# A decoder block on one core: unread matrix products, two normalisations moved to another engine, an earlier start of the retention

**Profile.** How to read it: one execution, slowest core, us unless ns; L and a number is a source line. 1 busy time by engine, 2 the same in 40 slices (tenths; PEclk the granted TensorE clock), 3 DMA queues, 4 the chain that set the end, 5 groups by cost and what they waited for, 6 DMA issues and landing times.

```text
span 286.8 us, 4584 instructions
## 1 busy us (share of the span) xinstructions
PE 222.5 (78%) x1291; PEld 159.1 (55%) x1299; DVE 232.3 (81%) x582; ACT 155.7 (54%) x373; POOL 187.6 (65%) x248
## 2 busy tenths in 40 slices
PE   0578059998999999998649998897959587697462
PEld 0434055556999998987316765545636253354351
DVE  4587999997878999997847989989845898888953
ACT  1278637866454543454321545370462977679764
POOL 7040007986888888894699999899998359601110
PEclk9999775999999999999989999998897979789868
DMA  7581000000000000000000000000000000000011
GB/s 197 152 230 38 0 2 0 0 2 2 0 3 0 2 0 1 2 2 19 10 9 13 22 15 18 11 0 0 0 1 0 3 0 0 1 29 29 19 38 37
DMA packets 10864, 6.53 MB, mean 23 GB/s; under 512 B 2236, under 2 KB 10198, under 8 KB 10840
## 3 DMA queue, kind: packets, MB, share of 16 engines
q1 hardware_dynamic: 10840, 6.24, 7.9%
HBM read 5.19 MB, written 1.05 MB: 22 GB/s over the span
## 4 chain that ended last, share of the span: by engine, by line
PE 50%; DVE 19%; POOL 14%; issue 9%; ACT 5%; SPq 2%; DMA 1%; POOLq 0%; DVEq 0%; ACTq 0%
PE bank L1326 6%; PE bank L1207 5%; PE bank L1256 5%; PE bank L1269 5%; PE bank L1228 5%; POOL zv L410 4%; POOL bcs L424 3%; PE bank L1335 3%; PE bank L1169 2%; PE bank L1387 2%; POOL zv L399 2%; POOL bcs L440 2%; PE bank L1238 2%; DVE rotT L1082 1%; DVE hm L1091 1%
## 5 line engine op out<-in xcount | busy, mean ns | idle before, releaser
L1326 PE MATMUL bank<-zv,upper 128*128 128x512 f32 x64 | 33.6, 640 | 9.6 <-POOL zv L410 9.6
L410 POOL TENSOR_TENSOR zv<-zv 128x512 f32<-128x512 f32 x32 | 39.6, 1259 | 1.3
L334 POOL TENSOR_TENSOR kq<-rotT,hb_col 64x1024 f32<-64x1024 f32 x16 | 30.5, 1909 | 4.4 <-DVE dcoef L964 1.8
L1024 DVE TENSOR_TENSOR zv<-bank,zv 128x512 f32<-128x512 f32 x32 | 21.6, 687 | 10.2 <-PE bank L1326 9.5
L1326 PEld LDWEIGHTS bank<-zv,upper 128*128 128x128 f32 x64 | 11.5, 193 | 22.3 <-POOL zv L410 17.3
L447 POOL TENSOR_SCALAR hdq<-hm,wsc 128x1 f32<-128x1 f32 x16 | 4.6, 288 | 29.1 <-DVE hm L1094 29.1
L949 DVE TENSOR_TENSOR kq<-bank,rotT 64x512 f32<-64x512 f32 x32 | 21.9, 685 | 1.9 <-PE bank L1228 1.4
L1335 PEld LDWEIGHTS bank<-ident,zv 128*128 128x128 f32 x128 | 19.0, 215 | 7.8 <-issue 7.8
L564 ACT ACTIVATE dec<-bank 128x512 f32<-128x512 f32 x16 | 9.6, 598 | 25.1 <-PE bank L1240 25.1
L315 POOL TENSOR_TENSOR rt<-bcn,feat 128x128 f32<-128x128 f32 x16 | 7.5, 470 | 22.5 <-DVE dotq L898 22.5
L1387 PE MATMUL bank<-vc,w 128*128 128x512 f32 x32 | 19.5, 706 | 1.5 <-ACT vc L640 1.4
(11 more groups left out here) (249 smaller groups left out, 678.4 us busy)
## 6 DMA issues: line engine op xcount, KB each, us to landing
x<-in_x_dram SPq DMA_DIRECT2D x4, 256.0 KB, 3.8
hbs_row<-in_ctxT_dram SPq DMA_DIRECT2D x16, 64.0 KB, 1.9
out_dram<-xo SPq DMA_DIRECT2D x8, 128.0 KB, 1.8
w<-in_w_dram SPq DMA_DIRECT2D x2, 256.0 KB, 3.1
hb_row<-in_hb_row_dram SPq DMA_DIRECT2D x1, 260.0 KB
hbs_row<-in_hbs_row_dram SPq DMA_DIRECT2D x1, 260.0 KB
w_big<-in_w_big_dram SPq DMA_DIRECT2D x1, 256.0 KB
w_q<-in_w_q_dram SPq DMA_DIRECT2D x1, 256.0 KB, 3.0
```

The lines of the kernel that those rows point to most:

```text
L334: gp.tensor_tensor(kq[rows, :, n % 2, :].rearrange("p (k h) s -> p k h s", k=2), rotT[rows, :, n, :].unsqueeze(2).broadcast_to([D - 2 * RO ...
L410: gp.tensor_tensor(outer[:, n % 2, half_, :].rearrange("p r (h e) -> p r h e", e=XE), keys[:, half_].unsqueeze(3).broadcast_to([128, XE // ...
L1024: ve.tensor_tensor(prod[:, half_, :].rearrange("p r (h e) -> p r h e", e=XE), bank[4 + 2 * (n % 2) + i][:, :].rearrange("p (r h e) -> p r ...
L1326: pe.matmul(bank[4 + 2 * (n % 2) + i][:, :], upper[:, :], half_.rearrange("p r d -> p (r d)"), start=True, stop=True).then_inc(s["csum_psu ...
```

**Starting point.**

| what | before |
|---|---|
| median of 3 runs | 288.16 us (288.15 to 290.92) |
| profiled execution | 288.63 us, span 286.8 us |
| busy, share of the span | PE 78%, PEld 55%, DVE 81%, ACT 54%, POOL 65% |
| mean granted TensorE clock | 0.925 of full speed |
| granted clock 30 to 40 us, 40 to 45 us, 45 to 60 us | 0.66, 0.72, 0.87 |
| POOL busy from 150 to 220 us | 67.9 of 70 us |
| DVE busy from 170 to 190 us | 19.0 of 20 us |
| share of the chain that ended last | PE 50%, DVE 19%, POOL 14%, issue 9%, ACT 5% |

**Task.**

```python
x = x + attn(layernorm(x))             # scan with decay; y = rmsnorm(y) * silu(z), then an output projection
x = x + retention(layernorm(x), ctx)   # q, k (xpos), v; sim = q k^T * decay; groupnorm(sim v) * silu(gate), projected
x = x + ffn(layernorm(x))

def act_quant(x):
    scale = 127.0 / clip(max(abs(x), axis=-1), 1e-05)
    return clip(round(x * scale), -128, 127) / scale

def ffn(x):
    h = act_quant(x) @ ternary(w1).T
    h = silu(depthwise_conv1d(h, conv_w, conv_b))
    return act_quant(h) @ ternary(w2).T
```

**Patch.** Two runs of matmuls whose products nobody reads (`keep_awake`) are added on TensorE, one behind the angle product and one behind the shift product. The third norm and the first rounding of quads 0 and 1 go from GpSimd to ScalarE; GpSimd keeps the power for their factor, at steps 8 and 12 of the retention loop, and adds one small product. The first query, key and value products of the retention, their rotation and the transposes ahead of them go into the last two steps of the core loop (a copy of the second norm gets another place in memory for that); GpSimd's two factors go behind the first outer product, and VectorE's last four first sums go behind the first query products.

```diff
@@ gpsimd
             gp.wait_ge(s["vc_ready"], 2 * B)
-            second_factor(NQ - 2)
-            y_factor(NQ - 1)
...
+            def third_factor(g):
+                quad = slice(QUAD * g, QUAD * g + QUAD)
+                gp.wait_ge(s["ln3_rstd"], g + 1)
+                gp.tensor_tensor(rstd[:, 2, quad], nwt[:, g % 2], nwt[:, 3], ALU.pow).then_inc(s["ln3_pow"], 1)
+                gp.wait_ge(s["ln3_pow"], g + 1)
+                if g < 2:
+                    gp.tensor_tensor(nmr3[:, quad], mv[:, 2, quad, 0], rstd[:, 2, quad], ALU.mult).then_inc(s["nmr3_ready"], 1)
             def third_norm(g):
-                gp.wait_ge(s["ln3_rstd"], g + 1)
...
+                third_factor(g)
                 due(gp, s["xr_ready"], QUAD * (g - 1))
                 for b in range(QUAD):
                     n = QUAD * g + b
                     gp.tensor_scalar(x3[:, g % 2, b, :], x[:, n, :], mv[:, 2, n, 0:1], rstd[:, 2, n:n + 1],
-                                     ALU.subtract, ALU.mult).then_inc(s["x3_ready"], 1)
-            def quantised(g):
+                                     ALU.add, ALU.mult).then_inc(s["x3_ready"], 1)
+            def rounded_up(g):
                 gp.wait_ge(s["qs_ready"], g + 1)
...
                     gp.tensor_scalar(xr[:, g % 2, b, :], x3[:, g % 2, b, :], qs[:, n:n + 1], MAGIC, ALU.mult, ALU.add)\
                         .then_inc(s["xr_ready"], 1)
+            def quantised(g):
...
                 if n == 0:
+                    y_factor(NQ - 1)
+                    second_factor(NQ - 2)
+                if n == 2:
                     second_factor(NQ - 1)
                     stream_bias(0)
                 if b == 1 and g + 1 < NQ:
                     stream_bias(g + 1)
-                if b == 1 and g >= 3:
+                if b == 0 and g >= 2:
+                    third_factor(g - 2)
+                if b == 0 and g >= 3:
                     quantised(g - 3)
-                if b == 2 and g >= 2:
-                    third_norm(g - 2)
             quantised(1)
             third_norm(2)
+            rounded_up(2)
             quantised(2)
...
                 if n == 2:
+                    rounded_up(3)
                     quantised(3)
@@ scalar
+            def third_norm(g):
+                act.wait_ge(s["nmr3_ready"], g + 1)
+                for b in range(QUAD):
+                    n = QUAD * g + b
+                    act.activation(x3[:, g % 2, b, :], x[:, n, :], ACT.Identity, scale=rstd[:, 2, n:n + 1],
+                                   bias=nmr3[:, n:n + 1]).then_inc(s["x3_ready"], 1)
+            def rounded_up(g):
+                act.wait_ge(s["qs_ready"], g + 1)
+                act.wait_ge(s["x3_ready"], QUAD * g + QUAD)
+                for b in range(QUAD):
+                    n = QUAD * g + b
+                    act.activation(xr[:, g % 2, b, :], x3[:, g % 2, b, :], ACT.Identity, scale=qs[:, n:n + 1],
+                                   bias=eps[:, 2:3]).then_inc(s["xr_ready"], 1)
...
+                if n == B - 1:
+                    xn2T_copy(0)
                 if 1 <= n <= B:
                     y_squares(n - 1)
...
-                if 11 <= n < 11 + QUAD:
-                    xn2(n - 11)
-                if n == B - 1:
-                    act.wait_ge(s["gram_psum"], B)
-                    xn2T_copy(0)
+                if 11 <= n < 13:
+                    xn2(2 * n - 22)
+                    xn2(2 * n - 21)
...
+                if b == 1 and g >= 2:
+                    third_norm(g - 2)
+                if b == 3 and g >= 2:
+                    rounded_up(g - 2)
@@ vector
-            for n in range(B + 3):
+            for n in range(B + 1):
...
+                if n == B:
+                    xpos(0)
                 if 1 <= n <= B:
                     gated_values(n - 1)
...
-                if n >= B and n < B + 2:
-                    xpos(n - B)
-                if n == B + 2:
-                    for m in range(B - QUAD, B):
-                        first_sum(m)
-                    second_moments(NQ - 1)
+                if n == B:
+                    xpos(1)
...
                 query_products(n)
+                if n == 0:
+                    for m in range(B - QUAD, B):
+                        first_sum(m)
+                    second_moments(NQ - 1)
@@ tensor
             pe.matmul(bank[1][:, :], upper[:, :], bcs[:, :, CG:CG + ROT], start=True, stop=True).then_inc(s["ang_psum"], 1)
+            keep_awake(0, 26)
             pe.wait_ge(s["cos_ready"], 1)
...
             pe.matmul(bank[1][:, 0:B * H], shift[:, :], sg[4][...], start=True, stop=True).then_inc(s["shift_psum"], 1)
+            pe.wait_ge(s["bc_sq"], 2 * B)
+            keep_awake(3, 9)
             pe.wait_ge(s["cumb_ready"], 1)
...
             for n in range(B + 3):
+                if n == B - 1:
+                    pe.wait_ge(s["kq_ready"], 2 * B)
+                    xn2_turned(0)
                 if n < B:
                     gram(n)
...
-                if n == B - 1:
-                    xn2_turned(0)
                 if 1 <= n <= B:
                     weighted_values(n - 1)
-                if n == B:
+                if n == B - 1:
                     pe.wait_ge(s["wv_ready"], 1)
                     qkv(0)
+                if n == B:
                     qkv(1)
```

More of the change, by code:

```diff
@@ L133, in bass_decoder_block @@
         nw2 = sb("nw2", [128, B])
+        nmr3 = sb("nmr3", [128, 2 * QUAD])
         eps = sb("eps", [128, 7])
@@ L173, in bass_decoder_block @@
         gate = kq[:, 0:2].rearrange("p i b s -> p i (b s)")
-        xnT2 = kq[:, 3:5]
+        xnT2 = [kq[:, 3:5, 2:4, :], kq[:, 3:5, 0:2, :]]
         hro = kq[:, 5:7].rearrange("p i b s -> p i (b s)")
@@ L194, in bass_decoder_block @@
             ln2_var ln3_pow ln3_rstd ln_mv ln_stats ln_std mb_ready mb_t memset_done nm_ready
[L195 to L202, removed]
+            nmr3_ready nmr_ready nwx_set o_kept o_psum outer_ready pad_set part_ready pr_abs
+            pr_ready prod_ready q_psum q_small qk_ready qk_t qs_ready ret_kept ret_psum rg_ready
+            rotT_psum rotT_ready rot_cos rot_ready rot_sin rr_ready rrs_ready rsd_ready rsq_ready
+            shift_psum sin_ready small sp_abs sp_exp sp_u stored tern_t tp_tanh val_ready vc_ready
+            w0_loaded w1_loaded w2_loaded w_abs w_sum w_tern wgt_ready wme_ready wout_ready wv_ready
+            wv_sum x1_ready x2_ready x3_ready xb_ready xdT_psum xdT_ready xd_ready xn2T_kept
+            xn2T_psum xn2_ready xnT_psum xnT_ready xn_ready xo_psum xo_ready xr_ready y_psum y_ready
+            y_sq ygT_psum ygT_ready yg_ready yr_ready yv_ready zv_ready
         """.split()
@@ L413, in outer_product @@
                         .then_inc(s["outer_ready"], 1)
+            def third_factor(g):
[5 more added lines that the diff above has]
+                    gp.tensor_tensor(nmr3[:, quad], mv[:, 2, quad, 0], rstd[:, 2, quad], ALU.mult).then_inc(s["nmr3_ready"], 1)
             def third_norm(g):
-                gp.wait_ge(s["ln3_rstd"], g + 1)
-                gp.wait_ge(s["memset_done"], 3)
-                gp.tensor_tensor(rstd[:, 2, QUAD * g:QUAD * g + QUAD], nwt[:, g % 2], nwt[:, 3], ALU.pow).then_inc(s["ln3_pow"], 1)
-                gp.wait_ge(s["ln3_pow"], g + 1)
+                third_factor(g)
                 due(gp, s["xr_ready"], QUAD * (g - 1))
@@ L602, in xn2T_copy @@
                 due(act, s["q_psum"], QUAD * (g - 1))
-                act.activation(xnT2[:, g % 2].rearrange("p b s -> p (b s)"), bank[0][:, :], ACT.Copy).then_inc(s["xn2T_kept"], 1)
+                act.activation(xnT2[g % 2], bank[0][:, :].rearrange("p (i j s) -> p i j s", i=2, j=2), ACT.Copy).then_inc(s["xn2T_kept"], 1)
             def gate_silu(g):
@@ L1059, in third_moments @@
                 ve.wait_ge(s["small"], count[0])
-                ve.tensor_scalar(mv[:, 2, quad, 0], ma[:, 0, quad], 0.5, None, ALU.mult).then_inc(s["small"], 1)
+                ve.tensor_scalar(mv[:, 2, quad, 0], ma[:, 0, quad], -0.5, None, ALU.mult).then_inc(s["small"], 1)
                 ve.scalar_tensor_tensor(out=ma[:, 3, quad], in0=ma[:, 1, quad], scalar=D / 4.0, in1=ma[:, 1, quad],
@@ L1302, in gate_product @@
                 due(pe, s["x2_ready"], g - 1)
-                pe.matmul(bank[0][:, :], w_q[:, D:2 * D], xnT2[:, g % 2].rearrange("p b s -> p (b s)"), start=True, stop=True)\
+                pe.matmul(bank[0][:, :], w_q[:, D:2 * D], xnT2[g % 2], start=True, stop=True)\
                     .then_inc(s["gate_psum"], 1)
@@ L1311, in qkv @@
                 bk = bank[2 + n % 2]
-                pe.matmul(bk[:, 0:D], xnT2[:, g % 2, b, :], w_q[:, 0:D], start=True, stop=True).then_inc(s["q_psum"], 1)
+                pe.matmul(bk[:, 0:D], xnT2[g % 2][:, b // 2, b % 2, :], w_q[:, 0:D], start=True, stop=True).then_inc(s["q_psum"], 1)
                 pe.wait_ge(s_ctx[b], 16 * g + 16)
```

**Effect.** Run time went up by 0.82%.

The changed kernel takes 291.04 us (median of 20 runs, 289.43 to 292.64). The kernel before, timed beside it in 20 runs, ranged from 287.92 to 291.72 us, median 290.62. By the medians of all runs the change costs 0.4 us; over the undisturbed runs alone the ratio is 1.0082 (95% interval 1.0058 to 1.0107), about 2.4 us on 288 us. Either way the kernel did not become faster.

The account below looks back on a forecast made before the run. Each of three stretches had its own limit: TensorE's low clock, waits on GpSimd, then GpSimd's pacing and stalls. 288.2 - 1.5 - 4 + 2.5 = 285.2 us, put at 284.9 us for shorter VectorE work; range 280.5 to 289.5 us.

Parts of the forecast that it names:

- The cost of the third norm's move: Second half of the retention loop: two GpSimd stalls of 7 to 9 us outweigh 10.9 us of work taken away, +2.5 us.
- The fill: Start of the retention loop: steps 0 and 1 start before GpSimd's statistics wait, power and bias, about 4 us earlier, -4 us.
- The unread products: Projection loop: TensorE's first two pairs of matmuls take about 1 us each, 1.8 us saved, most of it kept, -1.5 us.
- The shorter VectorE work beside an idle GpSimd: Contended VectorE work gets shorter while GpSimd idles, lowering the forecast from 285.2 to 284.9 us.
- The strongest way to the other side: Retention loop: two stalls drain GpSimd, TensorE and VectorE, 4 us apiece; VectorE pacing swallows the fill's gain; 291.5 us.

**Why the prediction was wrong.**

The main cause that the kernel did not become faster is the place of one small instruction. GpSimd's power for the third norm (1.02 us) was put at steps 8 and 12 of the 16 steps of the retention loop, where its operand, VectorE's third moments, comes from the end of the same step on VectorE. GpSimd works in program order, so it waited 7.07 and 7.66 us there with the next outer products behind it, and then VectorE and TensorE waited for those. With the power back at steps 10 and 14 and ScalarE's norm one step later, ahead of its logarithm, the same change takes 0.9708 of the time before instead of 1.0082: 3.7% of 288 us, about 10.8 us (9.2 to 12.3), hang on the place. One half of the quantisation goes a step later with it in that kernel, which was not tried apart. The reverse holds too, with nothing else touched: putting only the power early into the kernel before made two waits of 7.07 us and made it slower by 2.4%, 7.0 us (4.6 to 9.3). ScalarE's part has to be placed as well: with the power late but ScalarE's norm behind its logarithm, VectorE waited 4.19 and 5.84 us for the norm, and the ratio was 0.9983.

The forecast was 284.9 us with a range of 280.5 to 289.5 us; the measured median is 291.04 us. The sum started from 288.2 us, the median of three runs; in 20 runs beside the changed kernel the same kernel had a median of 290.62 us, so up to 2.4 us of the 6.1 us lie in that base and the rest in the terms. Point by point:

- **The cost of the third norm's move, forecast at +2.5 us, is the term that broke the sum.** The mechanism was forecast: two waits of 7 to 9 us on GpSimd that outweigh the 10.9 us of work taken from it. The size was wrong, for two reasons. The forecast's own figures do not give it: two waits of 7 to 9 us are 14 to 18 us, which less 10.9 us leaves 3.1 to 7.1 us. And it charged GpSimd's delay alone and put the refill of the other engines at nothing. With norm, power and rounding back on GpSimd the kernel took 0.9867 of the time before, so the move as made cost 1.0082 - 0.9867 = 2.15%, about 6.2 us (3.9 to 8.5 by the two intervals). GpSimd's own delay did come out at 2.5 us: its outer product was 1.76 us ahead of the kernel before at step 8 and 0.71 us behind at step 15. That is in part luck. Between these two points GpSimd's idle time grew by 13.9 us and its busy time fell by 11.4 us, but only 9.1 us of the moved work had stood there; the rest is mostly other work that became shorter. TensorE's sums of step 15 came 5.5 us late where GpSimd was 0.7 us late. After the second wait three outer products came 3.0 us apart, but TensorE's sums of steps 13, 14 and 15 began at 209.50, 215.41 and 220.33 us. The sums of step 13 and the reduction behind them took 3.78 and 1.63 us, against 1.88 and 1.05 us at step 14; ahead of the sums of step 15 the transposes of the quantised quad and the group norm's means followed in series, which in the kernel before ran while TensorE had to wait for GpSimd anyway. The sums behind the first wait took 3.74 us. Both slow sums ran at the lower of TensorE's two clocks: the granted clock was 1.00 from 196 to 203.4 us and 0.55 from 203.4 to 210 us, where TensorE had been idle for 8.40 us.
- **The fill, the earlier start of the loop, forecast at -4 us, carried about half of that in the trace.** The second sum on TensorE did come 4.7 us earlier, but the forecast took that for the gain of the loop. The power and the bias that had stood ahead of it (1.02 and 1.27 us) were put one step behind, on the same engine that paces the loop; from step 3 on the lead was 1.9 us. GpSimd's waits in the fill fell from 3.87 + 1.95 us to 1.74 + 2.24 us, that is by 1.84 us, and that idle time is what the pacing engine gained. By the times, fill and unread products together, without the norm's move, gave 0.9867 (0.9792 to 0.9942), 1.7 to 6.0 us, too wide to place the fill more closely; the trace of that kernel has the outer product of step 3 earlier by 1.6 us and a span shorter by 2.0 us, and it is the slowest of that kernel's four runs.
- **The unread products, forecast at -1.5 us, gave nothing that shows.** They held the granted clock at 1.00 from 30 to 60 us and made the second pair of projection matmuls take 1.02 us instead of 1.91 us, but taking them out left the ratio at 1.0079 against 1.0082, known to about 1.4 us. The trace is finer: GpSimd left the loop at 64.34 us with them, at 64.21 us without them and at 64.08 us in the kernel before. VectorE (14.6 us of 15) and GpSimd (13.4 us of 15) were the limit; the prediction itself named GpSimd's rotation as a feeder of that loop and still counted most of the gain.
- **The shorter VectorE work beside an idle GpSimd, put at 0.3 us, was seen.** One addition of 128 x 4 in the third moments took 1.12 us beside a working GpSimd before and 0.16 us beside the waiting one. VectorE's busy time fell from 232.3 to 230.8 us; what that was worth in time is not shown.
- **The strongest way to the other side was named with 291.5 us**: two waits that drain the pipeline at 4 us apiece, and a fill whose gain is swallowed. The drained pipeline is what happened: the two waits that the early power alone made in the kernel before cost 7.0 us, near the 8 us. The fill was not swallowed, and how 291.5 us adds up from these terms was not said, so that it lies close to 291.04 us is in part luck. Slower by over 1%, which had the chance 0.13, did not come; by the ratio the outcome lies within 1%, which had 0.35.

That GpSimd cannot pass over a waiting instruction is also stated by the Trainium skill: "PSUM — Partial Sum Buffer", section "Engine vs sequencer instructions", calls the queues of ScalarE, VectorE and GpSimd strictly first in, first out. The trace agrees: the outer product of step 9 needed nothing from the power, and VectorE and ScalarE had made its operands by 176.0 us, yet it began at 181.40 us, 1.25 us after the power did, behind 7.07 us of waiting.

For the shorter VectorE work the Trainium skill gives a reason in "SBUF — State Buffer", section "SBUF: two separate sides": a VectorE operation with two inputs in SBUF and a GpSimd operation that reads SBUF exclude each other for a whole instruction. The 1.12 us against 0.16 us agree with that, and the slow addition ended at 183.83 us, where GpSimd's outer product ended at 183.81 us; no run here isolates it.

Part of the loss came back in the tail. VectorE's second sum of the third quad began 3.7 us later than before (226.88 against 223.19 us), the span grew by 1.7 us. One part of that return can be read off: the third norm of the last quad took 1.75 us on GpSimd instead of 3.15 us.

**What to carry to other kernels.**

Work taken off a busy engine can lose all of its gain if what stays there has to wait (1.0082 instead of 0.9708 here): before a remainder is placed in a loop, ask at which step of the producer its operand is ready, and leave it as many steps behind as the engines run apart (here two). When one engine's wait drains the others, count the refill on every engine with its woven work, not only the waiting engine's own delay. And an earlier start or a faster feed is worth the idle time that the pacing engine loses, not the lead of the first product.

**What the runs showed of the hardware.**

On GpSimd the time of an operation of one size depends on its arithmetic. The first fence has all tensor-scalar operations on 128 x 128 of third norm and quantisation in the kernel before (busy us, mean ns), the second those of the third norm in the changed kernel; there the mean is stored with its sign turned and added.

```profile
L424 POOL TENSOR_SCALAR bcs<-x,mv,rstd 128x128 f32<-128x128 f32 x16 | 13.6, 862 | 0.4
L440 POOL TENSOR_SCALAR bcs<-bcs,dq 128x128 f32<-128x128 f32 x16 | 12.5, 792 | 0.0
L434 POOL TENSOR_SCALAR bcs<-bcs,qs 128x128 f32<-128x128 f32 x16 | 6.1, 397 | 3.3 <-DVE qs L1075 3.3
```

```profile
L428 POOL TENSOR_SCALAR bcs<-x,mv,rstd 128x128 f32<-128x128 f32 x8 | 4.0, 510 | 0.2
```

Subtract and multiply takes 862 and 792 ns, multiply and add 397 ns, and add and multiply 510 ns for the same work as the 862 ns. Two comparisons show that this is not other work beside it. In the kernel with third norm and rounding back on GpSimd the mean is subtracted again, and the norm of the last quad, at the same place and beside the same VectorE operations, takes 3.17 us (first line) instead of the changed kernel's 1.75 us (second line).

```profile
238.99 3.17 POOL L426 TENSOR_SCALAR bcs<-x,mv,rstd 128x128 f32<-128x128 f32 x4
```

```profile
244.19 1.75 POOL L428 TENSOR_SCALAR bcs<-x,mv,rstd 128x128 f32<-128x128 f32 x4
```

And four subtract-and-multiply operations of the quantisation take 2.86 us in the changed kernel behind the second hole (204.66 us), where every other engine is idle. Turning the sign of the mean thus took about two fifths off the two norms that stayed on GpSimd (6.40 us before, 3.98 us now), an effect that the prediction did not see.
